# First-layer expert products of 128 columns, issued as four of 32 columns on the four column groups

## What was changed

One product over 128 columns of weights becomes four, each with 32 of these columns, the same input, and 32 partitions of the same PSUM bank as its output. The semaphore is raised by the last of the four. Waits, banks and order stay as they are.

```diff
                 for p in range(2):
                     bank_free(tile, (duo, p))
                     x = chunk(2 * (j + p) + o, eb, k) * 128
-                    t_.matmul(duo_bank(duo, p), w1s[:, x:x + 128], zst[:, o, j + p],
-                                   start=True, stop=True).then_inc(s_hp1, 1)
+                    bank = duo_bank(duo, p)
+                    for q in range(4):
+                        mm = t_.matmul(bank[32 * q:32 * q + 32], w1s[:, x + 32 * q:x + 32 * q + 32], zst[:, o, j + p],
+                                       start=True, stop=True)
+                    mm.then_inc(s_hp1, 1)
```

## The program it belongs to

```python
# S, R, M, K = 8, 16, 64, 4    H, G = 32, 64    xf: 5952 x 192
z = jnp.einsum('nd,sdr->nsr', xf, P)
scores = jnp.einsum('nsr,smr->nsm', z, C)
topv, topi = jax.lax.top_k(scores, K)
w = jax.nn.softmax(topv, axis=-1)
h = jax.nn.gelu(jnp.einsum('nsr,nskrh->nskh', z, W1g) + b1g)   # W1g, b1g: of the 4 chosen experts
yl = jnp.einsum('nskh,nskhr->nskr', h, W2g) + b2g
comb = jnp.einsum('nskr,nsk->nsr', yl, w)
out = jax.nn.gelu(comb @ G1 + g1b) @ G2 + g2b
```

## Where the time went without the edit

| what | value |
|---|---|
| median of 2 runs | 1519.88 us (1518.54 to 1521.21) |
| profiled execution, its own time | 1517.18 us |
| its span in the trace | 1515.2 us |
| granted TensorE clock, mean | 0.945 of full speed |
| TensorE products busy | 1326.8 us (88%), 7608 of them |
| weight loads busy | 580.6 us (38%) |
| VectorE busy | 1164.2 us (77%) |
| ScalarE busy | 1098.3 us (72%) |
| GpSimd busy | 1055.2 us (70%) |
| chain that ended last, second-layer products (L1652) | 23% |
| the same, first-layer products (L1640) | 23% |

### Profiler output for the unedited kernel

The page is one execution under the profiler, slowest core; times in us unless marked ns, Lnnn a source line. Parts: engine busy times, 40 slices in busy tenths (PEclk is TensorE's granted clock), DMA queues, the critical chain, the costliest instruction groups (busy, mean ns, idle before and its releaser), DMA issues.

```text
span 1515.2 us, 24965 instructions
## 1 busy us (share of the span) xinstructions
PE 1326.8 (88%) x7608; PEld 580.6 (38%) x7608; DVE 1164.2 (77%) x3407; ACT 1098.3 (72%) x2675; POOL 1055.2 (70%) x771
## 2 busy tenths in 40 slices
PE   4743888888889888876899999999999999999996
PEld 4731555555556555543222222222222222222222
DVE  5672488888888888887687878888788887878874
ACT  0242455566555555642799999999999999999995
POOL 6660366667666666664588887877888778887785
PEclk7865999999999999996799999999999999999998
DMA  9535412211211122214221421214222142221410
GB/s 264 127 98 72 63 36 66 81 59 57 68 58 57 59 64 71 67 49 111 58 55 43 84 61 45 64 46 88 61 49 58 47 93 46 64 58 45 89 33 11
DMA packets 93604, 103.22 MB, mean 68 GB/s; under 512 B 12244, under 2 KB 90604, under 8 KB 93190
## 3 DMA queue, kind: packets, MB, share of 16 engines
q1 hardware_dynamic: 89120, 92.76, 23.9%
q10 hardware_dynamic: 2240, 5.08, 2.3%
q0 software_dynamic: 2112, 3.79, 1.0%
HBM read 64.83 MB, written 33.52 MB: 65 GB/s over the span
## 4 chain that ended last, share of the span: by engine, by line
PE 60%; DVE 19%; ACT 7%; issue 4%; POOL 4%; DMA 3%; SPq 2%; ACTq 1%; POOLq 0%; DVEq 0%
PE code L1652 23%; PE ring L1640 23%; DVE arena L1207 4%; PE ring L1528 3%; DVE arena L1196 3%; DVE arena L1216 2%; PE ring L1498 2%; PE ring L1539 2%; DMA arena<-in_x 2%; ACT arena L1028 1%; DVE arena L1288 1%; ACT arena L884 1%; PE ring L1447 1%; ACT arena L898 1%; SPq L520 1%
## 5 line engine op out<-in xcount | busy, mean ns | idle before, releaser
L1408 DVE TENSOR_TENSOR arena<-ring,arena 128x496 f32<-128x496 f32 x1008 | 612.7, 668 | 155.6 <-ACT ring L1016 155.5
L800 POOL TENSOR_TENSOR arena<-arena 128x992 f32<-128x992 f32 x264 | 604.4, 2299 | 153.2 <-ACT arena L1028 143.2
L1016 ACT ACTIVATE ring<-ring 128x496 f32<-128x496 f32 x1008 | 513.6, 585 | 15.4 <-PE ring L1640 15.3
L1652 PE MATMUL code<-arena,w_pad 128*32 128x496 f32 x3072 | 398.6, 591 | 2.3 <-ACT arena L1032 2.3
L1640 PE MATMUL ring<-arena,w_stack 99*128 99x496 bf16 x1536 | 394.7, 378 | 5.6 <-DVE arena L1408 5.0
L1640 PEld LDWEIGHTS ring<-arena,w_stack 99*128 99x128 bf16 x1536 | 119.5, 98 | 410.9 <-DVE arena L1408 192.9
L1028 ACT ACTIVATE arena<-ring 128x992 f32<-128x992 f32 x252 | 255.0, 1012 | 6.5
L1498 PE MATMUL ring<-arena 96*128 96x372 f32 x384 | 140.7, 497 | 9.3 <-ACT arena L898 7.9
L1652 PEld LDWEIGHTS code<-arena,w_pad 128*32 128x32 f32 x3072 | 61.2, 108 | 158.8 <-DVE arena L1408 102.6
L733 POOL TENSOR_TENSOR arena<-arena 128x372 f32<-128x372 f32 x96 | 91.6, 973 | 35.6 <-DVE arena L1257 35.4
L1498 PEld LDWEIGHTS ring<-arena 96*128 96x128 f32 x384 | 71.9, 195 | 78.9 <-ACT arena L898 26.2
(11 more groups left out here) (134 smaller groups left out, 1646.0 us busy)
## 6 DMA issues: line engine op xcount, KB each, us to landing
arena<-gates SPq DMA_DIRECT2D x48, 496.0 KB, 6.6
gates<-arena SPq DMA_DIRECT2D x16, 744.0 KB, 10.4
arena<-h_scratch SPq DMA_DIRECT2D x32, 279.0 KB
arena<-z_parts SPq DMA_DIRECT2D x144, 62.0 KB, 2.3
h_scratch<-arena SPq DMA_DIRECT2D x16, 279.0 KB
z_parts<-arena SPq DMA_DIRECT2D x48, 93.0 KB, 1.8
arena<-h_scratch SPq DMA_DIRECT2D x12, 372.0 KB
out_h<-arena SPq DMA_DIRECT2D x12, 372.0 KB
```

The lines of the kernel that those rows point to most:

```text
L800: p_.tensor_tensor(gated[:, quad % SPACES, j:j + 2], hid[:, POOL_DUOS.index(duo) % 2], gst[:, block // EB, j:j + 2], ALU.mult).then_inc(s_ ...
L1016: a_.activation(product, product, ACT.Gelu_apprx_tanh).then_inc(s_hid, 1)
L1408: v_.tensor_tensor(gated[:, quad % SPACES, j + p], duo_bank(duo, p), gst[:, block // EB, j + p], ALU.mult).then_inc(s_gat, 1)
L1652: mm = t_.matmul(code_bank[32 * j:32 * j + 32, 0:TN], w2p[:, chunk(2 * j + o, eb, k)], gated[:, quad % SPACES, j], start=(quad == 0), stop ...
```

## Measured

The edit saved 1.7% of the run time.

The kernel after took a median of 1494.2 us (1490.83 to 1497.57, two runs) against 1519.88 us before: a ratio of 0.9831 with a 95% interval of 0.9804 to 0.9858. That is 25.7 us less, outside the predicted range (1499 to 1577) and on the other side of 1519.88 than the forecast of 1524. The change is under 2%, but its interval lies clear of 1.

What follows compares the result with a forecast made beforehand. The prediction took TensorE to bound the expert stage, with ScalarE nearly full. It said 5 us of added cost and a gain of up to about 22 us nearly cancel, and forecast 1524 us, range 1499 to 1577.

Steps and rivals of the forecast that it cites:

- What bounds the kernel: Expert stage, some 750 us: the chain runs through TensorE alone, busy 198.71 of 200 us, with ScalarE at 194.19.
- Four column groups stream side by side: First-layer products: four 32-column products run together as in the second layer, instead of nearly fourfold the 0.94 us.
- strongest case for a slower kernel: First-layer rounds: bf16 streams at 485 ns like f32, adding 384 us, 1904 us; slower by over 2% had chance 0.25.
- Weight loads and issue: First layer: 12 added load-product pairs per quad; at 68 ns each 57 us more, 1577; 5 us taken.
- the round stays at 235 ns, and sharing the array costs nothing: Expert first layer: a round of four bf16 products keeps about 235 ns, since column groups share the array free.
- a shorter switch: Two switches per quad: products on one column group need not wait for all four to drain; about 22 us, 1498.
- The cap: Expert stage: ScalarE's idle share, 5.8 of 200 us, limits the gain from shorter switches to about 22 us.

## Afterwards

### Why the prediction was wrong

**The main cause of the measured time.** The change takes out the two switches per quad between products on all 128 columns and products on 32-column groups. Each costs about 0.12 us of TensorE. Before the change a quad (four first-layer products of 128 columns and eight second-layer passes on 32-column groups) took 0.94 us for the first layer and 0.97 us for the second; after it 0.84 and 0.83. TensorE was the limit of the expert stage, so the time fell, but only by 25.7 us, since ScalarE took over as the limit. With half of the gelu left out in both kernels, so that ScalarE had time to spare, the same change brought 71.6 us (1508.34 to 1436.71).

**What bounds the kernel: right.** The prediction took TensorE as the pace-setter with ScalarE close behind. Cutting 285 us of ScalarE's work from the kernel before moved it by only 10 us.

**Four column groups stream side by side: right.** Sixteen bf16 products of 496 columns take 0.84 us, 210 ns for a round of four. The prediction's strongest case for a slower kernel, that the array takes in four bf16 streams no faster than the second layer's four f32 streams (485 ns a round, 1904 us), did not happen. A bf16 round takes half the time of an f32 round (two in 0.83 us, or 415 ns each). It takes as long as one bf16 product of 128 columns, as these start 0.21 us apart in the kernel before. The Trainium skill, in "TensorE: Matmul & The Clock Gate", section "Measured speedup vs the span model", has a group of tiles take one product's duration plus about 4 ns for each further tile. The traces agree within a few ns: in the kernel with the first and last product split, four narrow products span 0.39 us where one lasts 0.378.

**Weight loads and issue: an added cost that did not come.** The prediction held open 37 ns more a round, from logit products that come 68 ns apart, and put 5 us of it into its sum. Sixteen products in 0.84 us are 52 ns apart on average, and the rounds of four follow each other every 0.21 us, as the wide products did. The 12 added pairs of load and product per quad cost no time that the trace shows.

**The step that failed: the round stays at 235 ns, and sharing the array costs nothing.** The prediction read 0.94 us / 4 = 235 ns as the price of a first-layer product. A product there takes 210 ns, and about 0.10 us of the 0.94 was a switch. It read the second layer's 0.97 us as two passes at 485 ns, and checked this against the product of the layer behind the experts (g1, 64 columns), whose two passes of equal length alone took 0.98 us. That check could not tell: this product also stands between neighbours of another width, and both figures hold one switch. The neighbour to compare with was the last layer's group (g2, 124 columns), which before the change followed the first layer at nearly equal width: four passes in 0.65 us. Between narrow products they take 0.84 us, in the kernel after with half of the gelu left out. The durations hinted at it too: an f32 pass lasted 591 ns and a bf16 product of the same 496 columns 378. If the difference of 213 ns is one bf16 stream, an f32 pass streaming twice as long, the pass streams for 426 ns, and two rounds make 0.85 us and not 0.97.

Two kernels show that it is the switch. They split the same number of first-layer products, two of a quad's four. With only the first and last product of a quad split, there were still two switches, and the kernel took 1522.3 us, ratio 1.0022 to before. With only the middle two split there were four, and it took 1599.2 us, ratio 1.0535. Per quad that is 1.67 us of TensorE with no switch, 1.91 and 1.89 with two and 2.13 with four, or 0.11 to 0.12 us each. The Trainium skill says in "TensorEngine Tiling (Array Packing)", section "Key Properties": "Changing tiling mode (not just tile) drains the TensorE". The runs agree that a change of mode costs time. In the trace of before, the second layer's weight loads began together with their products; after, 0.21 us ahead of them. How much of the price is the drain and how much the load that doesn't run ahead was not separated. The load seems a good part: a switch into bf16 products of 128 columns, whose load takes 98 ns, costs about 0.1 us, and one into the f32 products of 124 columns, whose load takes about 185 ns, costs 0.19 us. No run varied the load alone.

**The gain was named and then left out of the sum.** The prediction did speak of a shorter switch, capped it at 22 us by ScalarE's idle time, gave 1498 us, and said that this and the added cost nearly cancel. They don't: 22 us less and 5 us more give about 1503, while 1524 is the 5 us alone, with the gain at nothing. The cap was close, as 25.7 us came. But the gain was not sized from rows, and its opponent, the issue cost, had no row of this kind of product behind it. By the price that the runs gave, the gain is 2 x 0.12 x 384 = 92 us on TensorE, far beyond the cap.

**The cap was a little low.** The prediction took ScalarE's idle share as all that could be gained. ScalarE went from 342 to 355 instructions in 200 us, 3.8% more, where its idle share was 2.9%. Busy time counts the tail of an activation that has no successor yet: two in a row take 1.04 us, four in a row 2.00 us. Closing gaps also overlaps tails, so idle time understates what an engine can still do.

### What to carry to other kernels

Where products on all 128 columns alternate with products on column groups, look at each group's time from its start to the next group's start, and subtract the stream: what is left over at every change of width is the switch. Here, issuing the wide product as four narrow ones removed it at no cost in streaming, but only if every neighbour is narrow too; splitting only some of them moved the switches (1.0022 of the time before) or added more (1.0535). Before counting the gain, look for the next engine in line: here 72 us of TensorE's gain were worth 26 us, as ScalarE was within 3% of full.

### What the runs showed of the hardware

- A change between 128-column and 32-column products costs 0.11 to 0.12 us on average, at a granted clock of 1.00, and also between two bf16 products of one layer (a quad of 2.13 us with four changes, 1.91 with two, 1.67 with none). Into f32 products of 124 columns it cost 0.19 us (0.84 against 0.65 us).
- Four bf16 products of 32 columns, side by side, take no longer than one of 128: rounds and products both start 0.21 us apart.
- A weight load of 32 columns takes 95 ns and one of 128 columns 98 ns in bf16, so four narrow loads are no cheaper each; they overlap (four span 0.11 to 0.12 us).
- With one width throughout, the second layer's weights are loaded 0.21 us ahead of its products, across a change from bf16 to f32 and from 99 to 128 rows.
- The mean recorded duration of the gelus that VectorE gates rose from 585 to 701 ns while ScalarE got more done, and their records overlap more. In the same 200 us, 264 of 585 ns filled 134.5 us before, and 275 of 709 ns filled 150.5 us after. A longer record is thus no sign of a slower engine. What lengthens it was not looked into.
